# Keys made under the gathers: a graph layer whose first stage writes only the gather table

## The edit

The first stage makes only the table: statistics two quads at a time, with four buffers for x instead of two. The keys move into the first ten gather blocks (`shadow_block`, `key_work`), three quads in one block and two in the next; for that x is loaded and normalised a second time. The dense work of these ten blocks is not done there: their sums are turned and kept in the buffer that later holds y. In the next ten blocks (`double_block`, `double_work`) two blocks' dense work is done per gathered block, one in each half of its 34 tiles. From block 20 on the order is the old one. The rows of x for the dense work get a second buffer.

```diff
+    DELAY = 10
+    XB = 4
+    TABLE_GROUPS = [(0,), (1,)] + [(q, q + 1) for q in range(2, NQ, 2)] + [(NQ,)]
+    KEY_QUADS = [3 - b % 2 for b in range(DELAY)]
...
-        xin = [early(QT * D).rearrange("p (s d) -> p s d", d=D) for _ in range(2)]
+        xin = [early(QT * D).rearrange("p (s d) -> p s d", d=D) for _ in range(XB)]
...
         @block.scalar
+            def shadow_block(b, u):
+                first, second, *third = KEYS_OF[b]
+                for q in range(4):
+                    indices(b + 1, q, 1 - u)
+                take_turned(first)
+                take_strip(b, -1, u)
+                exp_keys(first)
+                key_rows(first + 1)
+                if b > 0:
+                    scale_sums(b - 1, 1 - u)
+                for q in range(4, NBT):
+                    indices(b + 1, q, 1 - u)
...
+            def double_block(b, u):
+                for half in range(2):
+                    d = 2 * (b - DELAY) + half
+                    for q in range(4 * half, 4 * half + 4):
+                        indices(b + 1, q, 1 - u)
+                    if d > 0:
+                        copy_sums(d - 1)
+                    block_xn(d, half)
+                    if d > 0:
+                        rectified(d - 1)
+                    take_strip(b, 2 * half - 1, u)
+                    block_xnT(d)
+                    block_queries(d)
...
+            for q in range(NQ + 1):
+                normalise(q)
+                first_part(q)
...
         @block.tensor
+            def key_work(b, k, u):
+                for j, kq in enumerate(KEYS_OF[b]):
+                    o = j * (11 if len(KEYS_OF[b]) > 2 else 17)
+                    if k == o:
+                        turn_rows(kq)
+                    if k in (o + 3, o + 4):
+                        keys(kq, k - o - 3, b)
+                    if k in (o + 7, o + 8):
+                        add_keys(kq, k - o - 7)
+                if k == 10 and b > 0:
+                    pe.wait_ge(s["kb_made"], 2 * KEYS_OF[b][0] + 2)
+                    turn_sums(b - 1, 1 - u, pd[:, 3, :])
+            def double_work(b, k, u):
+                if k == 16:
+                    turn_sums(b - 1, 1 - u, pc[:, 1, :])
+                half, at_k = divmod(k, TB // 2)
+                d = 2 * (b - DELAY) + half
+                if d > 0:
+                    if at_k in (0, 1):
+                        mixed_product(d - 1, at_k)
+                    if at_k in (2, 3):
+                        neighbour_product(d - 1, at_k - 2)
+                    if at_k == 14:
+                        turn_y(d - 1)
...
+                if at_k == 5:
+                    turn_xn(d)
+                if at_k in (7, 8):
+                    queries(d, at_k - 7)
+                if at_k in (12, 13):
+                    normalizers(d, at_k - 12)
+                if at_k in (15, 16):
+                    base(d, at_k - 15, half)
...
         @block.vector
+            def double_block(b, u):
+                d = 2 * (b - DELAY)
+                one_hots(b, 2)
+                one_hots(b, 3)
+                if d == 0:
+                    key_matrices()
+                else:
+                    middle(d - 1)
+                    middle_stats(d - 1)
+                query_features(d)
+                one_hots(b, 4)
+                join_strips(b - 1, 1 - u)
+                one_hots(b, 5)
+                normalise_queries(d)
+                one_hots(b, 6)
+                keep_sums(b - 1, pc[:, 1, :])
+                one_hots(b, 7)
+                middle(d)
+                middle_stats(d)
+                query_features(d + 1)
...
```

More of the change, by code:

```diff
@@ L69, in build_layer @@
     AHEAD = NBT
+    DELAY = 10
+    XB = 4
+    TABLE_GROUPS = [(0,), (1,)] + [(q, q + 1) for q in range(2, NQ, 2)] + [(NQ,)]
+    GROUP_OF = {q: g for g, qs in enumerate(TABLE_GROUPS) for q in qs}
+    KEY_QUADS = [3 - b % 2 for b in range(DELAY)]
+    KEYS_OF = [list(range(sum(KEY_QUADS[:b]), sum(KEY_QUADS[:b + 1]))) for b in range(DELAY)]
+    assert sum(KEY_QUADS) == NQ + 1
     PARTS = 2
@@ L196, in build_layer @@
         assert at["yT"] <= YT and at["ring"] <= RING
-        xr, xn2, xT2, pq, qb, aggS, rl, x1, yr = (work[:, n * 512:(n + 1) * 512] for n in range(9))
+        xr0, xn2, xT2, pq, qb, aggS, rl, x1, yr = (work[:, n * 512:(n + 1) * 512] for n in range(9))
+        XR1 = MSGS + KEPT * SW
+        xr = [xr0, ring[:, XR1:XR1 + 2 * D]]
+        assert XR1 + 2 * D <= RING
         late_at = [0, PART_WORDS]
@@ L288, in block_dmas, with x_dmas, xr_dmas, table_stored @@
             return 16 * (d + len(TAILS)) if isinstance(d, int) and d == NB - 1 else 16 * (d + 1)
+        def x_dmas(n):
+            return 16 * (n // XB + 1) + sum(16 for tail in (NQ, 2 * NQ + 1) if tail <= n and tail % XB == n % XB)
+        def xr_dmas(d, u):
+            return 16 * (d // 2 + len(TAILS)) if isinstance(d, int) and d == NB - 1 else 8 * d + (16 - 8 * u)
+        def table_stored(eng):
+            for m in range(XB):
+                eng.wait_ge(s[f"xn_stored{m}"], 16 * len(range(m, NQ + 1, XB)) + (16 * (len(TAILS) - 1) if m == NQ % XB else 0))
+        def over_late(eng, body):
+            with eng.Fori(DELAY, (NB - 3) // 2) as i:
+                body(2 * i, 0)
+                body(2 * i + 1, 1)
+            for b in range(NB - 3, NB + 1):
+                body(b, b % 2)
         def over_quads(eng, body, peeled=2, after=None):
@@ L335, in build_layer @@
         minus1 = sb("minus1", [P, 1])
-        nv, nh, ny = sb("nv", [P, QT]), sb("nh", [P, QT]), sb("ny", [P, QT])
+        nv, nh, ny = (sb(n, [P, 2 * QT]) for n in ("nv", "nh", "ny"))
         NEWTON = 3
@@ L518, in edge_list, with load_x, store_parts @@
                              lst[(ET - 1) * P:E].rearrange("(a e) -> a e", a=1)).then_inc(s["raw_loaded"], 16)
-            quad_io(sp, x, xin[0], 0, s["x_loaded0"], False)
-            quad_io(sp, x, xin[1], 1, s["x_loaded1"], False)
+            def load_x(n):
+                quad_io(sp, x, xin[n % XB], n % (NQ + 1), s[f"x_loaded{n % XB}"], False)
+            def store_parts(q):
+                sp.wait_ge(s["lo_made"], q + 1)
+                quad_io(sp, xn_table, xp[q % XB], q, s[f"xn_stored{q % XB}"], True)
+            for n in range(XB):
+                load_x(n)
             sp.wait_ge(s["raw_padded"], 1)
@@ L542, in lists @@
-            def lists(q):
-                if q == 1:
+                load_x(q + XB)
+                if q > 0:
+                    store_parts(q - 1)
+                if q == 3:
                     sp.wait_ge(s["raw_padded"], 2)
                     edge_list(src)
-            over_quads(sp, stage1, LISTS, lists)
-            store_parts(NQ, 0)
+            store_parts(NQ)
             if_general(sp, general_sp)
[L551 to L563, removed]
@@ L564, in _, with transfers @@
-            over_blocks(sp, stage3)
+            table_stored(sp)
+            for d in range(2):
+                block_io(sp, x, xr[d], d, s[f"xr_loaded{d}"], False)
+            for kq in range(NQ + 1 - XB):
+                sp.wait_ge(s["xn_ready"], NQ + kq + 2)
+                load_x(NQ + 1 + XB + kq)
+            def transfers(d, u):
+                if is_int(d, 0):
+                    return
+                if not (isinstance(d, int) and d >= NB - 1):
+                    sp.wait_ge(s["based"], d)
+                    block_io(sp, x, xr[1 - u], d + 1, s[f"xr_loaded{1 - u}"], False)
+                sp.wait_ge(s["x1_made"], d)
+                block_io(sp, x1_rows, x1, d - 1, s["x1_stored"], True)
+                sp.wait_ge(s["y_made"], d)
+                block_io(sp, y_rows, yr, d - 1, s["y_stored"], True)
@@ L666, in first_part @@
[L666 to L690, removed]
+            def tiles_of(q):
+                return list(enumerate(TAILS)) if q == NQ else [(t, P) for t in range(QT)]
@@ new lines, in normalise, with first_part @@
+            def normalise(q):
+                act.wait_ge(s["p1_stats"], GROUP_OF[q] + 1)
+                wait(act, s["lo_made"], q - 1)
+                for t, n in tiles_of(q):
+                    col = q * QT + t
+                    ins = nc.scalar.activation(xnb[q % 2][0:n, t, 0:D], xin[q % XB][0:n, t, :], ACT.Identity,
+                                               bias=nmr_a[0:n, col:col + 1], scale=rstd_a[0:n, col:col + 1])
+                ins.then_inc(s["xn_ready"], 1)
+            def first_part(q):
+                act.wait_ge(s["xn_ready"], q + 1)
+                wait(act, s[f"xn_stored{q % XB}"], 16 * (q // XB))
+                for v, n in whole(q):
+                    ins = nc.scalar.activation(xp[q % XB][0:n, v, 0:D], xnb[q % 2][0:n, v, 0:D], ACT.Copy)
+                ins.then_inc(s["hi_made"], 1)
@@ new lines, in key_rows @@
+            def key_rows(kq):
+                if kq > NQ:
+                    return
+                load = NQ + 1 + kq
+                act.wait_ge(s["rows_unscaled"], 1)
```

(222 more changed lines are left out.)

242 lines of the change are left out of this document (100 added, 142 removed).

## What the kernel has to compute

```python
xn = layernorm(x)                                             # 12500 x 256, float32
# graph branch: mean of the neighbours' rows
msgs = xn[src]                                                # 212500 gathered rows
agg  = segment_sum(msgs, dst, N) / max(counts, 1)
gnn  = relu(agg @ W_l.T + b_l + xn @ W_r.T) + xn
# linear attention over all nodes, 8 heads of 32
q = elu(xn @ wq + bq) + 1;  k = elu(xn @ wk + bk) + 1;  v = xn @ wv + bv
kv, k_sum = einsum('lhd,lhe->hde', k, v), k.sum(0)
mix = ((q @ kv) / (q @ k_sum + 1e-6)) @ wo + bo
x = x + gnn + mix
y = layernorm(x)
# feed-forward: a router picks 2 of 8 experts from the mean of y, for all nodes alike
out = x + layernorm(sum_of_2_gated(gelu(y @ W1 + b1) @ W2 + b2) + y) * gamma + beta
```

## The kernel as it stood

| | us |
|---|---|
| median of 3 runs | 2955.67 (2952.29 to 2956.36) |
| profiled execution, own time | 2952.71 |
| its span in the trace | 2951.2 |
| PE busy | 2208.7 (75%) |
| DVE busy | 1441.6 (49%) |
| ACT busy | 897.4 (30%) |
| POOL busy | 1654.0 (56%) |
| chain that ended last | POOL 49%, PE 23%, issue 17%, DVE 6% |

### One profiled run, no edit

How to read it: one execution, slowest core, us unless ns; L and a number is a source line. 1 busy time by engine, 2 the same in 40 slices (tenths; PEclk the granted TensorE clock), 3 DMA queues, 4 the chain that set the end, 5 groups by cost and what they waited for, 6 DMA issues and landing times.

```text
span 2951.2 us, 37166 instructions
## 1 busy us (share of the span) xinstructions
PE 2208.7 (75%) x10858; PEld 1646.9 (56%) x10858; DVE 1441.6 (49%) x3363; ACT 897.4 (30%) x2104; POOL 1654.0 (56%) x1705
## 2 busy tenths in 40 slices
PE   7997676676667666766666766676766679999998
PEld 6775454444445444444444444444444469999997
DVE  7884434433443343344334334433433357777777
ACT  4552212121212122122212212221221145655565
POOL 2226777777777777777777777777777500000000
PEclk9997777777877777777877778777777789999999
DMA  5333444444444444444444444444444322122122
GB/s 151 110 118 98 126 122 122 121 124 119 125 122 121 122 122 126 117 126 122 121 121 122 124 119 125 122 122 120 121 126 118 96 84 69 64 64 85 64 64 67
DMA packets 192237, 327.00 MB, mean 111 GB/s; under 512 B 32703, under 2 KB 138216, under 8 KB 192200
## 3 DMA queue, kind: packets, MB, share of 16 engines
q0 software_dynamic: 80160, 219.14, 26.1%
q1 hardware_dynamic: 111624, 107.01, 11.4%
q10 hardware_dynamic: 416, 0.39, 0.1%
HBM read 275.21 MB, written 51.20 MB: 111 GB/s over the span
## 4 chain that ended last, share of the span: by engine, by line
POOL 49%; PE 23%; issue 17%; DVE 6%; DMA 2%; ACT 2%; POOLq 1%; DVEq 0%; SPq 0%; ACTq 0%
POOL ring L638 49%; PE pd L1136 9%; PE pa L1121 5%; PE pc L1121 5%; PE pd L998 1%; DMA ring<-xn_table,idxb 1%; ACT yT L651 1%; DVE bst L1184 1%; DVE yT L1222 1%; DVE nv L1206 1%; PE pd L1007 1%; PE pa L1091 1%; PE pa L1092 1%; DMA yT<-in_x 1%; POOLq L634 0%
## 5 line engine op out<-in xcount | busy, mean ns | idle before, releaser
L638 POOL DMA_INDIRECT ring<-xn_table,idxb x1661 | 1592.7, 959 | 510.7 <-issue 499.5
L1091 PE MATMUL pa<-ring,ohh 128*128 128x256 f16 x1661 | 507.5, 323 | 649.9 <-DMA ring<-xn_table,idxb 622.5
L1091 PEld LDWEIGHTS pa<-ring,ohh 128*128 128x128 f16 x1661 | 188.2, 113 | 791.5 <-issue 517.9
L1092 PE MATMUL pa<-ring,ohh 128*128 128x257 f16 x1661 | 514.1, 327 | 0.0
L1345 DVE TENSOR_TENSOR ohh<-pc,edges 128x512 f16<-128x512 f32 (+1 forms) x391 | 272.9, 719 | 210.1 <-PE pa L1092 201.5
L1136 PE MATMUL pd<-parts 128*128 128x256 f32 (+1 forms) x1568 | 312.2, 282 | 1.8 <-DVE parts L1523 1.8
L998 PE MATMUL pd<-mats,work 128*128 128x256 f32 x784 | 294.1, 513 | 1.6 <-DVE work L1371 1.5
L998 PEld LDWEIGHTS pd<-mats,work 128*128 128x128 f32 x784 | 185.3, 262 | 138.8 <-issue 107.0
L1136 PEld LDWEIGHTS pd<-parts 128*128 128x128 f32 (+1 forms) x1568 | 253.0, 188 | 10.3 <-DVE parts L1523 2.4
L737 ACT ACTIVATE ring<-pa 128x257 f32<-128x257 f32 x196 | 73.8, 377 | 590.4 <-PE pa L1092 590.3
L1092 PEld LDWEIGHTS pa<-ring,ohh 128*128 128x128 f16 x1661 | 188.9, 114 | 93.5 <-issue 30.3
(11 more groups left out here) (197 smaller groups left out, 3666.0 us busy)
## 6 DMA issues: line engine op xcount, KB each, us to landing
ring<-xn_table,idxb POOLq DMA_INDIRECT x1661, 2.8
yT<-in_x SPq DMA_DIRECT2D x24, 512.0 KB, 4.0
xn_table<-ring SPq DMA_DIRECT2D x24, 512.0 KB, 4.8
work<-in_x SPq DMA_DIRECT2D x48, 256.0 KB
x_rows<-work SPq DMA_DIRECT2D x48, 256.0 KB
y_rows<-work SPq DMA_DIRECT2D x48, 256.0 KB
work<-y_rows SPq DMA_DIRECT2D x24, 512.0 KB, 4.3
work<-x_rows SPq DMA_DIRECT2D x24, 512.0 KB, 3.9
```

The costliest lines, as they stand in the source:

```text
L638: pool.indirect_dma_start(out=msgs[:, k, 0:PARTS * D], out_offset=None, in_=xn_table[:, :], in_offset=bass.IndirectOffsetOnAxis(ap=idxb[:, ...
L1091: mm(pa[:, t % 2, 0:D], oh[:, slot, :], msgs[:, k, 0:D], start=begins, stop=False, skip_group_check=True)
L1092: ins = mm(pa[:, t % 2, 0:D + 1], oh[:, slot, :], msgs[:, k, D:2 * D + 1], start=False, stop=ends, skip_group_check=True)
```

## Forecast, written ahead of the run

The prediction took TensorE to bound most of the first stage, then GpSimd's gathers, about 42.5 us a block. Its sum was 2955.7 - 118 (earlier first gather) + 30 (waits) = 2868 us, range 2830 to 2940.

## On the chip

New time over old: 0.969, so faster.

The changed kernel takes 2860.43 us (median of 4 runs, 2859.07 to 2868.52) against 2955.22 us: a ratio of 0.969, 95% interval 0.9678 to 0.9702, 95 us faster. In the profiled executions the span goes from 2951.2 to 2857.8 us, 93.4 us less.

The account below looks back on a forecast made before the run.

Parts of the forecast that it names:

- The first stage is bound mostly by TensorE; without the keys it gets shorter: First stage, until the first gather at 243.11 us: TensorE busy 63.55 of 70 us; the change takes key products out.
- Two quads share the statistics' chain: First stage, VectorE: 1.4 us of statistics per quad, with a short chain now shared by two quads.
- 4 us a quad, the first gather at about 125 us: First stage: 4 us a quad puts the first gather at about 125 us instead of 243, 118 us earlier.
- Dense and key work fits under the gathers; 29 us a block with keys, 35 with two blocks' dense work: Twenty gather blocks: TensorE needs 29 us with keys, about 35 with double dense work, both under 42.5 a block.
- Chained waits show, 30 us: Twenty gather blocks: products, exponentials and reciprocals alternate in short chains, so some waits show; 30 us charged.
- The clock may stay at 0.76, near 2998 us: Rival, twenty blocks: at clock 0.76 they need 39 and 46 us plus waits, giving back 160 us; slower: chance 0.10.

## Review

### Why the prediction was right, by two errors that cancel

The main cause is what the prediction named: the first gather starts 98.9 us earlier, at 144.2 instead of 243.1 us, because the key work has left a first stage that it bounded, and the gathers that it now runs under are paced by GpSimd, so it costs little there: 9.4 us from the first to the last gather.

- "The first stage is bound mostly by TensorE; without the keys it gets shorter": right. With only the keys and the dense work moved (statistics one quad at a time, two buffers) the first gather came at 185.9 us, 57 us earlier. That run took VectorE's and ScalarE's part of the keys away too, so that TensorE was the limit among the three rests on its 63.55 busy us of 70.
- "Two quads share the statistics' chain": right, and worth more than the clause it got. With the chain made once per quad again the first gather came at 184.9 instead of 144.2 us. The grouping is two fifths of the gain, since after the move VectorE, not TensorE, sets the pace of the stage (36.4 of 40 us busy).
- "4 us a quad, the first gather at about 125 us": this is the term that was mis-sized. A quad takes 4.6 to 4.7 us, and the first gather came at 144.2 us; 118 us were forecast here and 98.9 came. The estimate left out two things. GpSimd's subtraction of 2.06 us holds one of VectorE's small steps for as long as it runs, once or twice a group; with the subtraction cut to an eighth of its columns the first gather came at 133.4 us, so this is 10.8 of the 19 us between 125 and 144.2. And each group begins with a wait of about 1 us for x. The hold could be seen before: in the groups of the old first stage the step that writes nv (variance plus a constant), on 4 numbers a partition, had a mean of 1,195 ns, beside 159 ns for a step like it (the lines below, from the kernel before between 60 and 200 us). The rest, 8 us, was not taken apart by a run; the trace shows VectorE waiting 5.7 us for the two edge lists.

```profile
L1206 DVE TENSOR_SCALAR nv<-mv 128x4 f32<-128x4 f32 x16 | 19.1, 1195 | 0.6
L1210 DVE TENSOR_TENSOR nh<-ny 128x4 f32<-128x4 f32 x46 | 7.3, 159 | 1.1
```

- "Dense and key work fits under the gathers; 29 us a block with keys, 35 with two blocks' dense work": right. At full clock it was 29.0 and 33.0 us (busy time times granted clock, 315.50 x 0.92 / 10 and 367.14 x 0.90 / 10). For the blocks with two blocks' dense work no run added more; there the trace alone shows the fit, ten blocks in 431.4 instead of 428.6 us.
- "Chained waits show, 30 us": wrong in size and in kind. From first to last gather it was 9.4 us more, and 9.3 of them are the gather instructions themselves, 1602.0 instead of 1592.7 us in sum. In the runs that edited only the table stage this stretch took 2106.8 to 2111.2 us, so the 9.4 is good to a few microseconds. The chained waits exist, 37 us for VectorE's features in the first ten blocks, but they lie inside the time that TensorE waits for gathers anyway. With the key products done twice TensorE's work rose by 7 us a block and the ten blocks by 2.7 us in all; with four times they rose by 142 us. So it was free because about 8 us a block were spare, not because TensorE doesn't matter.
- "The clock may stay at 0.76, near 2998 us": it didn't (and 29 us at 0.76 would be 38, not the 39 that this way used); it was granted at 0.92 and 0.90 in the two stretches, and 0.97 to 0.99 where more products were added. The Trainium skill, "TensorE: Matmul & The Clock Gate", section "What's actually happening", has a clock that passes either half or all of its pulses (1.2 or 2.4 GHz) by how busy the engine has been. The trace agrees: its clock records hold only 0.5 and 1.0, and the mean rose where TensorE got more work, from 0.75 and 0.76. It did not rise in step: 33.0 us a block got 0.90, 29.0 us got 0.92.

19 us too early a start, 21 us too much for the waits, and 3.9 us from the part after the last gather, which the forecast left alone, nearly cancel: 2868 forecast, 2860 measured. So how near it came is luck, though either of the two errors alone (2887 or 2847 us) would have stayed in the range. Those 3.9 us can't be put down to the change: that part varied from 606.8 to 614.4 us among kernels that are alike there.

### What to carry to other kernels

Where a later stage is paced by an engine that issues transfers, move work from an earlier, serial stage under it; here it was free while work at full clock plus the waits in its chains stayed below the pace of the transfers (about 34.5 and 41.5 of 43 us, estimated) and not at 56 us, and the idle time before the paced products told how much was left. What the emptied stage then costs isn't the old time less the work moved: it gets a new limit, here a chain of small VectorE steps, and shortening that gave two fifths of the gain. When small operations have a long mean in a profile, see what another engine does at that moment before adding up durations.

### What the runs showed of the hardware

A VectorE step of 0.17 us that starts while GpSimd subtracts ends with the subtraction: 1.99 us beside one of 2.05, 0.27 us beside one of 0.45. Steps with two inputs in SBUF were held, and so was the TENSOR_SCALAR that writes nv (variance plus a constant); statistics with one input were not. The Trainium skill, "SBUF — State Buffer", section "Who interferes with whom", says that a VectorE instruction with two SBUF inputs contends with a GpSimd instruction that reads SBUF, and calls the port pair that they share an exclusive lock; the trace agrees: 11 of the 12 two-input steps that started inside a subtraction ended with it. The same section counts tensor_scalar, when it runs in a two-port mode, among the instructions that contend. That fits the step that writes nv, which has one input and was held six times of six, though no trace shows its mode. That step was held through several GpSimd instructions in a row, and beside ones that only write: in the run with the short subtraction its first lasted 5.42 us, until the last of four iotas and four memsets had ended.

Some gathers, which are GpSimd instructions too, got longer. In blocks 0 to 9 the 341 gathers took 331.8 us instead of 326.8, which is all of the 5.0 us that these blocks lost. The groups of the changed kernel and of the kernel before:

```profile
L671 POOL DMA_INDIRECT ring<-xn_table,idxb x341 | 331.8, 973 | 111.4 <-issue 108.7 <-PE pa L1241 1.8 <-ACT idxb L735 0.9
```

```profile
L638 POOL DMA_INDIRECT ring<-xn_table,idxb x341 | 326.8, 958 | 108.7 <-issue 105.6 <-PE pa L1092 1.8 <-ACT idxb L699 1.2
```

31 of them took more than 1.02 us, against 14 before. 27 of the 31 overlap the VectorE comparison that makes the 0/1 matrix; 94 gathers overlap it at all, so among the other 247 only 4 were long. In these blocks the change lets that comparison read its row of numbers from SBUF, because the PSUM bank where it stands otherwise holds the key sums. That does not explain the longer gathers: in blocks 10 to 19 the row is read from PSUM again, and 25 gathers were long against 13 before, all 25 beside the comparison. The trace shows long gathers and the comparison side by side, not that one holds the other; why there are more of them after the change is open.
